# Two-queue weight loads at the start, and two fewer weight-preparation steps per head in the first half of attention

**Profiler page.** One profiled execution on the slowest core, in us unless ns is written; L12 is line 12 of the kernel. 1 busy time (PEld: TensorE's weight loads), 2 busy tenths in 40 slices (PEclk: granted clock), 3 DMA queues, 4 the chain that ended last, 5 costly groups with the idle time before them and its releaser, 6 DMA issues.

```text
span 2011.6 us, 20120 instructions; the slowest of 8 cores (1984.9 to 2011.6 us)
## 1 busy us (share of the span) xinstructions
PE 1539.6 (77%) x5609; PEld 573.2 (28%) x5609; DVE 581.2 (29%) x1744; ACT 553.8 (28%) x995; POOL 145.5 (7%) x217
## 2 busy tenths in 40 slices
PE   0324665658879888988999993499889888988986
PEld 0111222112222222223233331344334333433432
DVE  1444555544454455444443400100100010011000
ACT  0001222323334444445666571022002101200210
POOL 2000000000110110010111100000000000000000
PEclk9765655556656667768788896599689969987998
DMA  4123444543444444445444405411231222123123
GB/s 111 46 55 120 135 140 136 179 126 96 107 115 107 106 98 102 86 96 125 115 123 116 111 6 164 114 32 52 74 116 52 77 82 84 42 83 102 47 69 115
DMA packets 184492, 194.20 MB, mean 97 GB/s; under 512 B 114590, under 2 KB 152480, under 8 KB 183360
## 3 DMA queue, kind: packets, MB, share of 16 engines
q10 hardware_dynamic: 42336, 97.00, 15.5%
q1 hardware_dynamic: 126240, 51.40, 11.4%
q0 software_dynamic: 15808, 44.52, 8.4%
HBM read 139.26 MB, written 29.49 MB: 84 GB/s over the span
## 4 chain that ended last, share of the span: by engine, by line
PE 51%; DMA 26%; DVE 12%; issue 6%; ACT 2%; POOL 1%; ACTq 1%; DVEq 0%; SPq 0%; POOLq 0%
PE psim L1131 11%; PE psim L1155 6%; PE pav L899 6%; DMA wtout<-wqbf 6%; PE pwork L1155 5%; PE pwork L865 5%; PE psim L818 4%; DMA wstage<-W 4%; PE psim L1046 3%; DMA ktok<-kvT_sb 3%; DMA xbufB<-x 2%; DMA xnTg<-xnt 2%; DVE qtmp L749 2%; DVE qhat L764 2%; DMA w2qt<-wtout 2%
## 5 line engine op out<-in xcount | busy, mean ns | idle before, releaser
L831 ACT ACTIVATE attnT<-psim,negC 128x512 bf16<-128x512 f32 (+3 forms) x511 | 300.8, 623 | 313.9 <-PE psim L818 107.1
L899 PE MATMUL pav<-attnT,v_sb 128*64 128x512 bf16 (+3 forms) x640 | 285.8, 450 | 32.0 <-DVE outunT L917 32.0
L1146 ACT ACTIVATE h1full<-psim,b_sb 128x512 bf16<-128x512 f32 x128 | 86.7, 687 | 635.6 <-PE psim L1131 562.2
L818 PE MATMUL psim<-qhatT,khsT 64*128 64x512 bf16 (+3 forms) x511 | 219.2, 429 | 53.9 <-ACT attnT L831 37.1
L1131 PE MATMUL psim<-xnTg,W1B 128*128 128x512 bf16 x1024 | 240.6, 379 | 16.3 <-ACT h1full L1146 16.3
L865 PE MATMUL pwork<-attnT,dind 128*2 128x512 bf16 (+3 forms) x640 | 180.6, 446 | 0.0
L1155 PE MATMUL psim<-w2ring,h1full 128*128 128x512 bf16 x512 | 170.2, 418 | 5.6 <-DMA w2ring<-w2qt 5.4
L1155 PE MATMUL pwork<-w2ring,h1full 128*128 128x512 bf16 x512 | 170.4, 418 | 0.0
L1181 DVE SCALAR_TENSOR_TENSOR y_sb<-psim,xbufB 128x512 f32<-128x512 f32 x16 | 11.1, 691 | 488.6 <-PE psim L1155 443.4
L517 DVE SCALAR_TENSOR_TENSOR wqbf<-qsc,wstage 128x512 bf16<-128x512 f32 x128 | 88.4, 691 | 210.5 <-DMA wtout<-wqbf 202.7
L1131 PEld LDWEIGHTS psim<-xnTg,W1B 128*128 128x128 bf16 x1024 | 99.0, 98 | 139.9 <-issue 22.8
(11 more groups left out here) (142 smaller groups left out, 1192.0 us busy)
## 6 DMA issues: line engine op xcount, KB each, us to landing
wstage<-W ACTq DMA_DIRECT2D x128, 512.0 KB, 4.0
w2ring<-w2qt SPq DMA_DIRECT2D x32, 512.0 KB, 3.6
w2ring<-w2qt ACTq DMA_DIRECT2D x32, 512.0 KB, 3.4
xbufA<-x POOLq DMA_DIRECT2D x16, 512.0 KB, 5.4
w1qt<-wtout POOLq DMA_DIRECT2D x32, 256.0 KB, 3.2
w2qt<-wtout POOLq DMA_DIRECT2D x32, 256.0 KB, 3.2
xbufB<-x POOLq DMA_DIRECT2D x32, 256.0 KB, 4.1
wstage<-Wq ACTq DMA_DIRECT2D x8, 512.0 KB, 4.2
```

The source lines that it names most:

```text
L818: cc=cc, po=po: tt.matmul(ring_ap2(slot, 0, 128, 0, w), khsT[po:po + 64, c * 128:(c + 1) * 128], qhatT[po:po + 64, bp, cc, j0 * 128:j0 * 1 ...
L831: ts_=ts_: s.activation(attnT[:, ts_, c, j0 * 128:j0 * 128 + w], ring_ap2(slot, 0, 128, 0, w), AF.Exp, bias=negC[:, 0:1]),
L899: w=w: t.matmul(pav[po:po + 64, j0 * 128:j0 * 128 + w], v_sb[:, c, :], attnT[:, ts_, c, j0 * 128:j0 * 128 + w], start=(c == 0), stop=False ...
L1146: s.activation(h1full[:, fc, 0:TW], PM1[rot][:, 0:TW], AF.Relu, bias=b1_sb[:, fc:fc + 1]),
```

**Starting point.**

| what | value |
|---|---|
| time, two runs | 2013.14 us and 2077.36 us (median 2045.25) |
| the profiled execution's own time | 2013.52 us |
| span of its slowest core (1984.9 to 2011.6 over the 8 cores) | 2011.6 us |
| PE busy | 1539.6 us, 77% |
| DVE busy | 581.2 us, 29% |
| ACT busy | 553.8 us, 28% |
| PE busy, 200 to 300 / 300 to 400 us | 62.57 / 61.95 us |
| PE busy, 600 to 700 / 1000 to 1100 us | 89.18 / 97.12 us |
| PE granted clock, 300 to 400 / 1000 to 1100 us | 0.53 / 0.83 of full speed |
| chain that ended last | PE 51%, DMA 26%, DVE 12%, issue 6% |

**Task.**

```python
def _quantize(W):                       # W1: 4096 x 1024, W2: 1024 x 4096
    gamma = jnp.mean(jnp.abs(W))        # needs all of W before any output
    return jnp.clip(jnp.round(W / (gamma + EPS)), -1.0, 1.0)

xn = _layernorm(x)
# attention: 16 heads of 64, one shared key and value head, 2 null keys, causal
out = x + attn(xn, Wq, Wkv, null_kv, Wout)
# feed-forward with ternary weights
h = relu(xn @ _quantize(W1).T + b1)
out = out + h @ _quantize(W2).T + b2
```

**Change tried.** The loads of Wkv and Wq at the start go in turn to the ScalarE and the SyncE queue, where all went to the ScalarE queue. The two additional preparation steps after each head of blocks 0 and 1 are left out; the order of the steps and the rest of the program are as they were, and `run_quant(len(quant_ops))` after the last head runs what is left then.

```diff
     for c in range(ND):
-        tl = prog.dma("scalar", lambda g, c=c: g.dma_start(
+        tl = prog.dma("scalar" if c % 2 == 0 else "sync",
+                      lambda g, c=c: g.dma_start(
             out=wstage[:, c % 2, 0:128], in_=Wkvr[:, c, :]), [t_wst[c % 2]])
...
     for c in range(ND):
-        tl = prog.dma("scalar", lambda g, c=c: g.dma_start(
+        tl = prog.dma("scalar" if c % 2 == 0 else "sync",
+                      lambda g, c=c: g.dma_start(
             out=wstage[:, c % 2, 0:D], in_=Wqr[:, c, :]), [t_wst[c % 2]])
...
                 if si < len(steps_next):
                     steps_next[si]()
                     si += 1
-            if B4 < 2:
-                run_quant(2)
```

**Effect.** Faster: a run takes 2.2% less time than it did.

The change makes the kernel faster: ratio 0.978, with a 95% interval of 0.9754 to 0.9807. The gain is clear of the noise; whether it is over 2% the interval leaves open. The medians are 2011.61 us before and 1969.18 us after, 42.4 us less. The medians are over all timed runs, while the ratio leaves out the runs in which the cores of one die ran at a lower granted clock and took longer. The profiled execution took 1965.94 us, its slowest core 1964.3 us. (Most lines of the changed file stand two lower than before, so L445 is now L447; behind the dropped lines the numbers agree again.)

A forecast was written before the change was run, and what follows sets the result against it. In block 0 the prediction took pass 1's weight loads and the sums behind them, not TensorE, as the bound. It summed 2013 - 37 + 5 + 7 - 3 = 1985 us, 8 times in 10 between 1955 and 2015 us.

The forecast's parts named there:

- Block 0, predicted 37 us less: Block 0 of attention: 32 tiles of pass 1 instead of 48, 16 x 2.3 us, about 37 us less, nearly all on the path.
- The 62% that the prediction gave for TensorE: Block 0 of attention: TensorE busy 62%, so not the bound; the waits run through pass 1's weight loads and sums.
- Block 1, predicted about even: Block 1 of attention: 16 more tiles of pass 1 add 37 us of VectorE, 8 fewer of pass 2 take at least 37 us out.
- The rival that had these 16 tiles paid in full: Block 1: +37 us if the 8 tiles given up had been hidden under TensorE; about 2022 us, no separate chance given.
- Block 3, predicted 5 us more: Block 3 of attention: 8 more tiles of pass 2 at 7.9 us take 63 us where four heads take 58, +5 us.
- The end of attention, predicted up to 7 us more: After the last chunk: the last step's transpose and store, 4.0 + 3.2 us, delay the fence by up to 7 us.
- The split of the first loads, predicted 3 us less: Start of the kernel: loads of Wkv and Wq on two queues give perhaps 3 us, since two buffers still pace them.

**Why the prediction was right, and which terms it had wrong.**

While attention runs, the kernel prepares the feed-forward weights in steps placed between its pieces: pass 1 loads each 512 KB tile and sums it, pass 2 loads it again, makes it ternary, transposes and stores it. The change takes steps out of blocks 0 and 1 of attention, so that they run later. The prediction put the kernel at 1985 us, with a gain mostly in block 0; it measured 1969.18 us, and the gain lies there. That the forecast came out no further off is in part luck: block 0 and block 1 gave 22 us more than it had for them, and the later blocks took some of it back for a reason that it didn't have.

- **The main cause.** In block 0 two load buffers met three weight tiles per head. The third tile's load could start only when the head's first sum had freed a buffer, and VectorE, whose in-order stream also carries the projections, stood still for about 2.5 us per head. With two tiles per head the waits before the sums in block 0 went from 57.6 to 22.7 us on the slowest cores, and block 0 from 339.2 to 287.7 us over the medians of the cores. That the wait is the buffers' doing, and not the count of steps, is shown by a kernel that kept every step and had a third buffer: its waits were 22.0 us, block 0 took 305.4 us, and its ratio was 0.9804 (0.976 to 0.9848) against 0.978 for the change. What is left from 305.4 to 287.7, 17.7 us, is close to the 16 sums that moved out (16 x 1.214 = 19.4 us), but no run shows that it is they; in one head that can be compared, a third sum without a wait cost 0.5 us (10.8 against 10.3 us).
- **Block 0, predicted 37 us less: the direction and the path were right, the size was not.** The step priced each tile that left at the mean of all 64 tiles, 2.3 us. The tiles that left were the third of each head, which cost a wait and a sum each: 51.5 / 16 = 3.2 us. The mean mixes them with tiles that were there in time. The 25 waits ahead of the 51 sums in block 0 could have told them apart. That the wait is a load's time minus the sum behind the first, as the order of the trace has it, could have been read from one head. (The 62% that the prediction gave for TensorE is of 200 to 400 us; over the whole block it was busy 170.72 of 336.10 us, 51%, which bears the step out.)
- **Block 1, predicted about even: nearly so,** 266.9 to 259.6 us. It takes 16 tiles of pass 1 and gives up 8 of pass 2. As the prediction had it, the one pays for the other: over the medians of the cores VectorE's waits there for loads ahead of the sums rose from 16.3 to 29.1 us, and those for transposes fell from 45.6 to 29.9 us. Dropping the steps in block 0 alone, where block 1 gives up only four of pass 2, made it 16.3 us longer; dropping them in block 1 alone made it 11.0 us shorter. The rival that had these 16 tiles paid in full, while the eight given up had been hidden, did not come about.
- **Block 3, predicted 5 us more: measured 8.7 us, but the reason isn't borne out.** The prediction had eight more tiles of pass 2 go round at the pace of transpose and store. The eight tiles came, but TensorE stood still for only 3.4 us more (10.0 to 13.4 us); the other 5.1 us are the same matmuls taking longer, at a granted clock of 0.853 against 0.871. The kernel with three buffers, which has no tile more there, was 5.4 us longer in block 3 at 0.849. So the near agreement is luck, and what lowered the clock stays open. Block 2, for which the prediction had nothing, was 3.9 us longer with the same 24 tiles.
- **The end of attention, predicted up to 7 us more: less than half of it.** On the slowest core the load of Wout, the first transfer that POOL issues behind the fence, went out 4.8 us after the last eviction's end before (1223.0 to 1227.8) and 7.4 us after (1180.8 to 1188.2), 2.6 us more. The transpose was done in the shadow of the last head's matmuls. Only the store counts, because GpSimd's queue had it behind the store of the last denominators: issued at 1182.79, it took 3.19 us.
- **The split of the first loads, predicted 3 us less: nothing.** The last chunk of Wq is scaled at 51.3 us, before at 51.5 us. The two buffers pace these loads, whichever queue issues them: before, a load went out of ScalarE's queue at 36.63 us, when the scaling that freed its buffer had ended at 36.55; after, one went out of SyncE's queue at 35.63, behind a scaling that had ended at 35.55. The Trainium skill bears on this on its page "DMA: Bandwidth & Descriptors", section "Issuing engines are not separate DMA queues": transfers from different engines run on the same 16 DMA engines, and issuing from several saves only the sequencer's time. These loads agree, with 0.2 us between one queue and two.

The sum of the stretches, -0.2 - 51.5 - 7.3 + 3.9 + 8.7 + 5.5 = -40.9 us, is close to the 42.4 us between the medians. The granted clock in block 0 was 0.60 before and 0.61 after on the slowest core, with TensorE busy for 170.72 and 169.12 us, so the clock doesn't explain the gain there. The 5.5 us in the feed-forward stage, which the change doesn't touch, were not followed up; on single cores that stage runs from 774.4 to 793.5 us before.

**What to carry to other kernels.**

Where an in-order engine carries both the critical chain and side work, count how many tiles of the side work fall between two stretches of the chain, and compare that with the number of buffers: the first tile beyond them is late by most of a load (here 2.4 us, where the load took 3.3 us), and its price is above the mean (here 3.2 against 2.3 us). Either spread the side work or add a buffer; here one more buffer of 512 KB gave 39 us and fewer tiles per head 42 us, though spread otherwise over the blocks, and the wait of nearly the same length in head after head was the sign. The Trainium skill's page "Perfetto Trace Analysis", section "Optimization Strategy", reads the same gap repeating over a stretch as a possible lack of buffers, on "the engine that should be saturated"; here the gap repeated on an engine that was busy for half of the stretch (166.38 of 336.10 us), and a third buffer took most of it away, with the engine's work as before.

**What had not been expected.**

Loads of pass 1 issued from SyncE's queue took the waits for the sums out of ScalarE's stream (58.8 + 16.9 us in block 0 before) and still made the kernel 0.46% slower (0.26 to 0.67%), about 9 us, of which 3.3 lie in block 0 and 3.2 in block 2. The trace shows what these loads do to their new queue: in block 0 of the slowest core it stands 147.5 us in 50 waits for the sums, up to 8.2 us at a time, and the transposes of the projections are issued from the same queue. TensorE's waits for the transposes of the layer norm rose:

```profile
PE psim L673 <- DMA xnT<-xnbf: 14.9, 6, 5.3
```

Before, this wait was 5.2 us in 4 times. That this makes the 9 us isn't shown.
